# First attention layer of a Perceiver layer: scores issued between value products, no filler products, and a separate semaphore for the quantised stage's scales

### Which function is being tuned?

```python
x = x + xattn(layernorm(x), ...)   # first layer: attention (16 heads of 32), then its MLP
x = x + attn(layernorm(x), ...)    # 4-bit weights with scales per 128 rows
x = x + ffn(layernorm(x), ...)     # low-rank experts

# inside xattn: the attention that the first half of the change touches
qkv_in = rat_read(hidden_states, attn_read_w, attn_read_g, attn_read_b, 3)
q, k, v = jnp.split(qkv_in, 3, axis=-1)
q, k, v = (jnp.einsum('bli,oi->blo', y, qkv_w[n]).reshape(b, l, NH, HD) for n, y in ...)
q, k = rope(q, pos), rope(k, pos)
scores = jnp.einsum('bqhd,bkhd->bhqk', q, k) / np.sqrt(HD)
p = jax.nn.softmax(jnp.where(mask, scores, -1e30), axis=-1)
o = jnp.einsum('bhqk,bkhd->bqhd', p, v).reshape(b, l, H)
hidden_states = rat_write(hidden_states, o, attn_wod_w, attn_wab_w, ...)

# inside attn: the products that the second half touches
w = (qw.astype(jnp.float32) - ZERO) * jnp.repeat(scales, GS, axis=0)
return x @ w
```

### What was edited?

In stage a, all fillers but four groups go; ten groups of 2 to 4 (and one of 2) stood between the turns of q and the output product. Of the products for V two are issued around the turns of q and k, and two between the rounds of scores. ScalarE's copy of V moves behind the first round of exponentials. In stage g the scales `ST` are loaded first, on a semaphore of their own, and the wait for the other six tables moves to the fifth pair of tiles.

```diff
-    WARM = (8, 16, 4, 4, 4, 4, 4, 4, 2, 4, 4, 2, 24)
+    WARM = (8, 16, 2, 24)
...
-            st.wait_used(act, "a", OUT - 1)
-            act.activation(V, banks[6][:, :], ACT.Copy).then_inc(v_read, 1)
...
             exponents(0)
+            st.wait_used(act, "a", OUT - 1)
+            act.activation(V, banks[6][:, :], ACT.Copy).then_inc(v_read, 1)
             exponents(1)
...
-            for o in range(A_OUTS):
-                pe.wait_ge(read.affine_act, 2 * o + 2)
-                pe.wait_ge(read.affine_dve, 2 * o + 2)
-                for k in range(4):
-                    st.direct_product(pe, "a", 4 * o + k, F[o][:, k * P:(k + 1) * P], banks[4 + o], k == 0, k == 3)
-            for n in range(2):
-                keep_warm(pe, banks[7], ident, WARM[2 + n])
...
-            keep_warm(pe, banks[7], ident, WARM[4])
...
+            for o in range(2):
+                pe.wait_ge(read.affine_act, 2 * o + 2)
+                pe.wait_ge(read.affine_dve, 2 * o + 2)
+                for k in range(4):
+                    input_product(o, k)
+            pe.wait_ge(read.affine_act, 6)
+            pe.wait_ge(read.affine_dve, 6)
+            turn_rotated(0)
+            input_product(2, 0)
+            turn_rotated(1)
+            input_product(2, 1)
+            pe.wait_ge(qk_copied, 2)
+            scores(0)
+            scores(1)
+            input_product(2, 2)
+            scores(2)
+            input_product(2, 3)
+            scores(3)
...
             pe.wait_ge(v_read, 1)
             turn_probs(0)
-
-            keep_warm(pe, banks[6], ident, WARM[5])
             turn_probs(1)
             for r in range(2, 4):
                 values(r - 2)
-                keep_warm(pe, banks[6], ident, WARM[4 + r])
                 turn_probs(r)
-            keep_warm(pe, banks[6], ident, WARM[8])
             values(2)
-            keep_warm(pe, banks[6], ident, WARM[9])
             values(3).then_inc(pv_done, 1)
-            keep_warm(pe, banks[6], ident, WARM[10])
...
-            keep_warm(pe, banks[6], ident, WARM[11])
+            keep_warm(pe, banks[6], ident, WARM[2])
             write.turn_side(pe, banks[3][:, 0:P], banks[5])
             for k in range(4):
                 st.direct_product(pe, "a", OUT + k, OT[:, k * P:(k + 1) * P], banks[0], k == 0, k == 3)
-            keep_warm(pe, banks[6], ident, WARM[12])
+            keep_warm(pe, banks[6], ident, WARM[3])
...
-        TABLES = 7 * 16
+        TABLES = 6 * 16
...
+            sp.dma_start(ST[:, :, :, :].rearrange("p a b c -> p (a b c)"), t["g_scales"]).then_inc(scales_loaded, 16)
             for dst, src in ((flat(rt[:, :, :]), t["g_rope"]), (mask[:, :], t["causal"]),
-                             (ST[:, :, :, :].rearrange("p a b c -> p (a b c)"), t["g_scales"]),
...
-            dve.wait_ge(tables_loaded, TABLES)
+            dve.wait_ge(scales_loaded, 16)
...
             def pair(n, k0, p):
+                if p == 4:
+                    dve.wait_ge(tables_loaded, TABLES)
...
-            act.wait_ge(tables_loaded, TABLES)
+            act.wait_ge(scales_loaded, 16)
...
                 act.wait_ge(st.codes_used, 2 * p + 2)
+                if p == 4:
+                    act.wait_ge(tables_loaded, TABLES)
```

More of the change, by code:

```diff
@@ L804, in _, with input_product, turn_rotated @@
                 read.turn(pe, (banks[o], banks[4 + o]), o)
-            for o in range(A_OUTS):
-                pe.wait_ge(read.affine_act, 2 * o + 2)
-                pe.wait_ge(read.affine_dve, 2 * o + 2)
-                for k in range(4):
-                    st.direct_product(pe, "a", 4 * o + k, F[o][:, k * P:(k + 1) * P], banks[4 + o], k == 0, k == 3)
-            for n in range(2):
-                keep_warm(pe, banks[7], ident, WARM[2 + n])
+            def input_product(o, k):
+                st.direct_product(pe, "a", 4 * o + k, F[o][:, k * P:(k + 1) * P], banks[4 + o], k == 0, k == 3)
+            def turn_rotated(n):
                 pe.wait_ge(rope_done, n + 1)
@@ L815, in _, with scores @@
                 mm.then_inc(qk_turned, 1)
-            keep_warm(pe, banks[7], ident, WARM[4])
-            pe.wait_ge(qk_copied, 2)
-            for r in range(4):
+            def scores(r):
                 f = slice(HD * r, HD * (r + 1))
@@ L1160, in grouped_query_attention @@
         fh = ar.sb("fh", [P, 1])
+        scales_loaded = s.sem("scales_loaded")
         tables_loaded = s.sem("tables_loaded")
```

### What does the profiler show before the change?

The page is one execution under the profiler, slowest core; times in us unless marked ns, Lnnn a source line. Parts: engine busy times, 40 slices in busy tenths (PEclk is TensorE's granted clock), DMA queues, the critical chain, the costliest instruction groups (busy, mean ns, idle before and its releaser), DMA issues. The chain is left out here.

```text
span 465.2 us, 11246 instructions; the slowest of 8 cores (460.3 to 465.2 us)
## 1 busy us (share of the span) xinstructions
PE 394.9 (85%) x3932; PEld 337.8 (73%) x3932; DVE 362.9 (78%) x949; ACT 298.0 (64%) x958; POOL 257.1 (55%) x228
## 2 busy tenths in 40 slices
PE   3788994879997689969799897899898899768996
PEld 2756764856766688859798797788797796766674
DVE  1664537576669887998998999999878899757895
ACT  1132632455761179958689889789889997528471
POOL 0000002620333169999899888787898899733542
PEclk9799798879999799986798999999999999979999
DMA  7999924119994499999999999999999999997001
GB/s 202 330 334 317 331 76 168 47 48 283 320 336 144 162 269 321 335 339 310 317 342 331 316 319 341 333 303 325 318 315 343 335 319 315 340 338 244 0 1 45
DMA packets 37723, 122.24 MB, mean 263 GB/s; under 512 B 7442, under 2 KB 7954, under 8 KB 37412
## 3 DMA queue, kind: packets, MB, share of 16 engines
q1 hardware_dynamic: 34434, 120.45, 79.0%
q10 hardware_dynamic: 3234, 1.09, 1.0%
HBM read 120.99 MB, written 0.52 MB: 261 GB/s over the span
## 5 line engine op out<-in xcount | busy, mean ns | idle before, releaser
L1684 PE MATMUL g_bank<-g_low_XH,ring 128*128 128x128 f16 x768 | 98.9, 228 | 13.4 <-DVE g_low_acc L1417 11.1
L1417 DVE SCALAR_TENSOR_TENSOR g_low_acc<-g_bank,g_low_ST,g_low_acc 128x128 f32<-128x128 f32 x380 | 101.8, 338 | 6.4 <-PE g_bank L1685 5.3
L1685 PE MATMUL g_bank<-g_low_XL,ring 128*128 128x128 f16 x768 | 98.8, 228 | 0.0
L1684 PEld LDWEIGHTS g_bank<-g_low_XH,ring 128*128 128x128 fp8e4 x768 | 78.5, 103 | 18.4 <-issue 14.2
L1685 PEld LDWEIGHTS g_bank<-g_low_XL,ring 128*128 128x128 fp8e4 x768 | 79.0, 103 | 1.5 <-issue 1.3
L1368 POOL TENSOR_TENSOR g_low_acc<-g_low_acc,g_z 128x512 f32<-128x512 f32 (+1 forms) x54 | 67.7, 1254 | 9.7 <-ACT g_z L1576 3.4
L253 POOL TENSOR_TENSOR WL<-ring,WH 128x512 fp32r<-128x512 f32 x25 | 33.7, 1362 | 69.2 <-ACT WH L244 67.0
L1417 DVE SCALAR_TENSOR_TENSOR g_acc_o<-g_bank,g_low_STO,g_acc_o 128x128 f32<-128x128 f32 x248 | 66.4, 341 | 2.0 <-PE g_bank L1685 1.8
L1684 PE MATMUL g_bank<-g_CH,ring 128*128 128x128 f16 x512 | 60.6, 219 | 4.5 <-ACT g_z L1576 2.3
L1576 ACT ACTIVATE g_z<-g_bank,g_low_ST 128x128 f32<-128x128 f32 x204 | 57.7, 448 | 6.7 <-PE g_bank L1685 6.6
L1685 PE MATMUL g_bank<-g_low_CL,ring 128*128 128x128 f16 x512 | 60.5, 219 | 0.0
(11 more groups left out here) (326 smaller groups left out, 816.8 us busy)
## 6 DMA issues: line engine op xcount, KB each, us to landing
ring<-in_g_stream SPq DMA_DIRECT2D x160, 512.0 KB, 11.1
ring<-in_m_stream SPq DMA_DIRECT2D x26, 512.0 KB, 19.6
ring<-in_f_stream SPq DMA_DIRECT2D x24, 512.0 KB, 19.1
ring<-in_a_stream SPq DMA_DIRECT2D x8, 512.0 KB, 16.1
residual<-in_x SPq DMA_DIRECT2D x4, 256.0 KB, 5.0
early<-in_a_read SPq DMA_DIRECT2D x1, 1024.0 KB, 11.9
early<-in_m_read SPq DMA_DIRECT2D x1, 1024.0 KB, 7.8
early<-in_g_scale_rows SPq DMA_DIRECT2D x1, 768.0 KB, 6.5
```

The lines of the kernel that those rows point to most:

```text
L1417: dve.scalar_tensor_tensor(out=dst, in0=src, scalar=scale, in1=dst, op0=ALU.mult, op1=ALU.add)\
L1684: pe.matmul(y, codes[:, c], high, start=True, stop=False)
L1685: mm = pe.matmul(y, codes[:, c], low, start=False, stop=True)
```

### How long did it take before?

| what | us |
|---|---|
| time, median of 2 runs (467.90 to 469.66) | 468.78 |
| the profiled execution's own time | 467.01 |
| its span on the slowest core | 465.2 |
| span of the 8 cores | 460.3 to 465.2 |
| busy PE / DVE / ACT / POOL | 394.9 / 362.9 / 298.0 / 257.1 |

### Faster or slower?

Run time went down by 1.4%.

| | before | after |
|---|---|---|
| time, median | 468.04 us (10 runs, 467.51 to 470.31) | 463.81 us (11 runs, 458.79 to 468.63) |
| the profiled execution's own time | 467.01 us | 459.91 us |
| its span on the slowest core | 465.2 us | 458.1 us |
| median span of its 8 cores | 464.3 us | 455.5 us |
| busy PE | 394.9 us | 385.6 us |

The ratio of after to before is 0.9857, 95% interval 0.9818 to 0.9897: about 6.7 us faster (468.04 x 0.0143), within 2%. Executions in which one die ran at a lower clock are left out of that ratio but not of the medians, so the medians differ by less, 4.2 us. The time also scatters more after the change, over 9.8 us where it was 2.8.

What follows compares the result with a forecast made beforehand. Stage a was taken as a serial chain over TensorE, VectorE and ScalarE; 3.3 + 3.8 + 0.8 = 7.9 us saved with the clock held, about 1 at half clock throughout, likeliest 4.3: 464.5 us, range 460.0 to 468.8.

Steps and rivals of the forecast that it cites:

- What the attention saves reaches the end one for one: Stage a: the ring is full again before stage g, so time saved in stage a should shorten the whole kernel equally.
- The scores start 3.3 us earlier: Stage a, rotated k to scores: k is turned at once, copied behind one V product; scores start near 39.0, not 42.28.
- Another 3.8 us behind the scores at full clock: Stage a, from the scores on: without fillers at full clock, the last value product starts another 3.8 us earlier.
- Half clock eats most of that: Stage a without fillers: 1.2 GHz for part doubles turns and value products, eating most of 3.8 us; output product up to 7.4.
- 0.8 us from the scales: Stage g: VectorE's 1.36 us wait for the tables goes; counted as 0.8 because the weight stream behind is nearly saturated.

### Why was the prediction right on the time and wrong on the clock?

The forecast was 464.5 us, 4.3 us faster, in a range of 460.0 to 468.8; measured were 463.81 us, and 6.7 us faster by the ratio. The runs with parts of the change were made on a second chip, beside the kernel before. The time lay in the range, but it came about in another way than described, and that the median is so near the forecast is luck: the attention and the scales each saved more than was counted, and 2 to 3 us of what the parts are worth alone did not show in the whole.

**Main cause.** The first layer's attention is one serial chain of TensorE, VectorE and ScalarE; the fillers stood in it, and so did V's products ahead of the scores. The attention part alone made the kernel 7.2 us faster (ratio 0.9847), and the traces show 7.2 us less between the last addition of the rotated k and the output product (27.5 to 20.3 us). Taking nine filler groups (34 products) out and keeping the order saved 4.7 us (ratio 0.9901). Changing the order and keeping the fillers saved 3.4 us (0.9928).

**What the attention saves reaches the end one for one: right for the attention part alone.** It saved 7.2 us in time and 7.2 in that stretch.

**The scores start 3.3 us earlier: right.** The forecast took the distance from the rotated k to the scores from 5.5 to 2.2 us; the traces read 5.49 and 2.20.

**Another 3.8 us behind the scores at full clock: right.** The traces show 3.8 us less from the scores' start to the copy of the attention's output (18.35 to 14.54).

**Half clock eats most of that: this step failed.** The forecast took it that without fillers TensorE would be granted half clock (1.2 GHz) and so give back most of the 3.8 us and part of the output product. Two things were wrong.

First, the fillers had not held the clock; the kernel before was granted 0.50 on all 8 cores in its attention, on seven of them inside a wait of TensorE of 2.56 us between the scores and the first turned probabilities. Putting V's last products between rounds of scores left a longest wait of 1.49 us, and six of eight cores were granted full clock throughout (3.4 us of half clock on the other two). With the new order and all fillers kept, none of the eight lost it. With the fillers out and the old order all eight lost it. Over all traces half clock was granted in this stretch to 24 of 24 cores in the old order and to 7 of 40 in the new one. In the old order the fall came later where the fillers were in, though: it came 8.5 to 13.0 us after the start of the rotated k's last addition and lasted 3.4 to 6.8 us, and without them after 6.1 to 9.4 us and lasted 6.8 to 10.2.

So the order is what decided, and that is shown: on the second chip alone 16 of 16 cores lost full clock to half in the old order, with fillers or without, and none of eight in the new order with all fillers. That the long wait itself loses the clock is not: without fillers five cores lost it before that wait began, and in the new order with the six filler groups behind the scores put back two lost it while TensorE never waited. The Trainium skill, "TensorE: Matmul & The Clock Gate", section "What's actually happening", says that activity is what releases the throttle on the array's clock. The traces agree where the order is all that differs (TensorE busy 14.40 of 15 us and granted 1.00 in the new order with all fillers); the last two cores do not fit it.

Second, the price was set too high. With fillers out and half clock granted for 6.8 to 10.2 us, the stretch from the scores to the output's copy took 15.15 us against 14.54: 0.6 us, the other order included. With the order kept, 3.4 us of half clock cost two cores of the change 0.5 and 0.7 us. The forecast doubled every turn and value product, but most of them run beside VectorE's and ScalarE's rounds: at half clock, with the fillers out, TensorE still waited 0.96 us for VectorE ahead of its second turn. The output product, feared at up to 7.4 us, took 3.70 us in every trace. With fillers in the chain a lower clock costs more: with those six groups put back, the two cores granted 0.81 and then half clock took 19.4 and 19.5 us from the scores to the output's copy, the six others 17.3 to 17.6; what each level took of that is not separated.

**0.8 us from the scales: too small.** It was read from one core's wait, 1.36 us, and cut because the weight stream behind it is saturated. Over eight cores the distance to the first sum fell by 2.1 us (10.4 to 8.3), and the scales part alone made the kernel 2.3 us faster (0.9952). With the attention left as it was, nothing was given back to the stream.

**What stays open.** The parts give 9.5 us (7.2 and 2.3), ratio 0.980; the whole change measured 0.9857 on both chips, once with an interval that begins at 0.9818, and so no faster than its attention part alone (0.9847). In the pair of traces of the first chip nearly all of it arrives: from the rotated k to the end, 429.4 to 420.5 us in the median of the cores, 8.9 us, but the slowest core's span fell by only 7.1. The metric takes the slowest of eight, and after the change the cores lie further apart, 450.6 to 458.1 us where it was 460.3 to 465.2. The single executions on that chip say where more of it goes. In four of the twelve after the change no core's mean granted clock lay under 0.93, and they took 458.8 to 459.9 us, about 9 us less than the mean before, 468.5. In six, two to six cores lay at 0.885 to 0.913, and they took 463.4 to 468.6 us. This was sorted after the fact, and of the kernel before only one execution there has its cores' clocks on record (0.930 to 0.941). So the missing 2 to 3 us seem to lie with cores that were granted less clock; whether the change brings that about, and how, is not shown.

### What carries over to other kernels?

Ask of each filler product which wait it fills: one that stands between two steps of a serial chain is paid in full, and it may not hold the clock if the long wait is elsewhere. Try real products in the long wait first, and price a lower clock only on the TensorE steps that the chain waits for. A wait that the profile shows on one core, for a transfer, should be read on all cores before it is priced. And a stretch of one trace can be set against that of another only with the granted clock of both beside it: the same attention took 27.5 us on one chip and 28.2 on the other.

### What was not expected of the hardware?

Besides 0.50 and 1.00 the second chip granted a third clock, to pairs of neighbouring cores. The whole change, first on core 0 and then on core 2 of the same execution:

```profile
100.00:106.00 6.00, 6.00 (x25) 3.98 (x24) 3.63 (x7) 4.20 (x8) 0.00 (x0) 1.00 0.97 281
107.00:121.00 14.00, 14.00 (x60) 10.46 (x59) 7.74 (x12) 9.84 (x18) 3.21 (x3) 0.81 0.97 300
```
```profile
107.00:121.00 14.00, 14.00 (x77) 10.85 (x76) 9.03 (x14) 10.63 (x19) 3.99 (x3) 1.00 1.01 295
```

Core 1 was granted 0.81 in the same stretch, cores 2 and 3 never. TensorE was busy all of it, so this is no fall after a wait. Stage m took 76.9 us on those two cores and 75.6 and 75.5 on the next two. In the traces with the fillers out and with the scales part alone all four pairs had such a stretch, from 33.7 to 35.5 us on and 4.9 to 13.7 us long, at the start of the chain from the rotated k to the output product. The Trainium skill, "TensorE: Matmul & The Clock Gate", section "Seeing it yourself", describes a peak-current limiter that takes the whole die to 13/16 of the clock once three of its cores run dense products. The level agrees (13/16 is 0.81); that it takes the whole die does not hold here, where two of a die's four cores kept 1.00. No such stretch stands in the two traces of the first chip.
